# Cross-attention and a 4-bit feed-forward: another load order, two heads to one turn of Q, the last exponentials at once, and a correction added by GpSimd

### Which function is being tuned?

```python
def _L0_xattn_ref(q, k, v, Wc, bc):
    ...
    scores = jnp.einsum('bghsd,bgtd->bghst', qh, kh) * scale
    probs = jax.nn.softmax(scores, axis=-1)
    out = jnp.einsum('bghst,bgtd->bghsd', probs, vh)
    out = out.transpose(0, 3, 1, 2, 4).reshape(b, s, D_MODEL)
    return out @ Wc.T + bc
...
def _L0_ffn_ref(x, W1, b1, W2, b2, s_act1, s_act2):
    ...
    x_q = fake_quant(x, s1, SIGNED_MIN, SIGNED_MAX)
    ...
    h = jnp.einsum('bsd,fd->bsf', x_q, W1_q) + b1_q
    h_q = fake_quant(jax.nn.relu(h), s2, UNSIGNED_MIN, UNSIGNED_MAX)
    ...
    out = jnp.einsum('bsf,df->bsd', h_q, W2_q) + b2_q
    return out
x = x + _L0_xattn_ref(_layernorm(x, axis=-1), ctx_512, ctx_512, L0_xattn_Wc, L0_xattn_bc)
x = x + _L0_ffn_ref(_layernorm(x, axis=-1), L0_ffn_W1, L0_ffn_b1, L0_ffn_W2, L0_ffn_b2, L0_ffn_s_act1, L0_ffn_s_act2)
```

### Which lines change?

Of the loads, V's first part goes behind the first maxima; the bias of the projection and x's batches 8 to 11 go ahead of them. The turns of Q for batches 1 and 2 go ahead of the second half of the scores. From batch 8 on, Q is packed with two heads in 32 columns: two turns in place of four, maxima from two products of 256 columns (keys of both heads with zeros between, KP, 1 MB more to load) in place of four of 128, and four DMAs per batch that shift each pair's second head into a place of its own in QT. For batches 14 and 15 the exponentials' scores of all four groups are issued together. COR is scaled and kept in fp32 on 128 partitions, GpSimd adds it to X1 once per batch, and the bf16 product is left out. Three small operations on the weight scales go from DVE to ScalarE, and b2 is loaded to all partitions.

```diff
+        CORRECT = {10: range(0, 2), 11: range(2, 5), 12: range(5, 9), 13: (9,)}
+        CORRECT.update({p: (p - 4,) for p in range(14, NB + 4)})
...
+            if b >= PAIRED:
+                if t is Q:
+                    return Q[:, b % RING, 0:HG // 2, :, :]
...
+            def load_pairs(c, a, b):
+                sp.dma_start(KP[:, a - PAIRED:b - PAIRED, :, :], kp[:, a - PAIRED:b - PAIRED, :, :]).then_inc(kp_in[c], 16)
+            def shift(b):
+                r = b % RING
+                sp.wait_ge(qts_done, b + 1)
+                for g in range(G):
+                    sp.dma_start(QT[32 * g:32 * g + HD, r, 1::2, :], QT[32 * g + HD:32 * g + 32, r, 0::2, :]).then_inc(shifted[r], 16)
             def loads(p):
...
             def loads(p):
                 if p == 0:
-                    sp.dma_start(BC[:, :], bc.rearrange("(a n) -> a n", a=1).to_broadcast([S, D])).then_inc(bc_in, 16)
-                    load_x(4)
...
+                if p == 4:
+                    load_pairs(0, PAIRED, 12)
...
+                if p == 6:
+                    load_pairs(1, 12, NB)
...
             load_x(0)
             load_k(0)
             load_x(1)
             load_x(2)
             load_k(1)
             load_x(3)
-            load_v(0)
+            sp.dma_start(BC[:, :], bc.rearrange("(a n) -> a n", a=1).to_broadcast([S, D])).then_inc(bc_in, 16)
+            load_x(4)
...
+                if b >= PAIRED:
+                    sp.wait_ge(shifted[r], 16 * G * ((b - PAIRED) // RING + 1))
...
+                if PAIRED <= p + 1 < NB:
+                    shift(p + 1)
...
             def correction():
                 pool.wait_ge(tot_done, 1)
-                pool.tensor_copy(COR[:, :], TOT[:, :]).then_inc(cor_done, 1)
+                pool.tensor_scalar(COR[:, :], TOT[:, :], SC[:, SS + 1:SS + 2], 0.0, ALU.mult, ALU.add).then_inc(cor_done, 1)
                 pool.wait_ge(cor_done, 1)
-                pool.tensor_tensor(RES[:, :], TOT[:, :], COR[:, :], ALU.subtract).then_inc(cor_done, 1)
-                pool.wait_ge(cor_done, 2)
-                pool.tensor_copy(COR[32:64, :], RES[32:64, :]).then_inc(cor_done, 1)
-                pool.wait_ge(cor_done, 3)
-                pool.tensor_copy(MID[64:96, :], RES[64:96, :]).then_inc(cor_done, 1)
-                pool.wait_ge(cor_done, 4)
-                pool.tensor_tensor(COR[64:96, :], RES[64:96, :], MID[64:96, :], ALU.subtract).then_inc(cor_done, 1)
-                pool.wait_ge(cor_done, 5)
+            def add_correction(b):
+                pool.wait_ge(ya_done, b + 1)
+                pool.tensor_tensor(X1[:, b, :], X1[:, b, :], COR[:, :], ALU.add).then_inc(xc_done, 1)
             def rstd2(b):
...
+                for b in CORRECT.get(p, ()):
+                    add_correction(b)
...
-            def scales_of_sums():
-                small(vec.tensor_scalar(SC[:, SW:SW + 2], AMAX[:, :], 1.0 / QMAX, 1.0, ALU.mult, ALU.mult), 5)
-                small(vec.tensor_tensor(SC[:, SS:SS + 2], SA[:, :], SC[:, SW:SW + 2], ALU.mult), 6)
-                vec.tensor_tensor(SC[:, CH:CH + 1], SC[:, SS:SS + 1], SC[:, RSA + 1:RSA + 2], ALU.mult).then_inc(scales, 1)
+            def one_over_scales():
+                dve.wait_ge(ss_done, 2)
                 vec.reciprocal(SC[:, RSS:RSS + 2], SC[:, SS:SS + 2]).then_inc(scales, 1)
...
             def result(k):
                 dve.wait_ge(o_done, k + 1)
+                dve.wait_ge(xc_done, k + 1)
                 vec.scalar_tensor_tensor(out=X[:, k, :], in0=o_bank(k), scalar=SC[:, SS + 1:SS + 2],
...
-                row_max(p, 0)
                 if p in FIRST_PAIR:
                     quantise(FIRST_PAIR[p])
+                row_max(p, 0)
...
+                    sc.copy(QT[:, b % RING, 0::2, :], P_QT[:, 0:2 * S].rearrange("p (j s) -> p j s", j=HG // 2)).then_inc(qts_done, 1)
...
+            def scales_of_sums():
+                sc.activation(SC[:, SW:SW + 2], AMAX[:, :], ACT.Copy, scale=1.0 / QMAX).then_inc(sw_done, 1)
+                act.wait_ge(sw_done, 1)
+                for w in range(2):
+                    sc.activation(SC[:, SS + w:SS + w + 1], SC[:, SW + w:SW + w + 1], ACT.Copy, scale=SA[:, w:w + 1]).then_inc(ss_done, 1)
+                act.wait_ge(ss_done, 2)
+                sc.activation(SC[:, CH:CH + 1], SC[:, SS:SS + 1], ACT.Copy, scale=SC[:, RSA + 1:RSA + 2]).then_inc(ch_done, 1)
...
-                for hh in range(HG):
+                for hh in range(HG if b < PAIRED else HG // 2):
                     last = tr(P_QT[:, hh * S:(hh + 1) * S], Q[:, b % RING, hh, :, :].rearrange("p g d -> p (g d)"), IDF[:, :])
...
+            def s_max_pair(b, g, j):
+                rows = slice(32 * g, 32 * g + 32)
+                return mm(P_S[:, g, 2 * j * S:2 * (j + 1) * S], QT[rows, b % RING, 2 * j, :],
+                          KP[rows, b - PAIRED, :, :].rearrange("p h t -> p (h t)"),
                           start=True, stop=True, tile_position=(32 * g, 0))
...
+            def last_exponents(b):
+                pe.wait_ge(nm_row[b % RING], rows_in(b))
+                pe.wait_ge(red_done, 2 * NB)
+                pe.wait_ge(pr_done, 2 * b)
+                for g in (2, 3, 0, 1):
+                    last = s_exp(b, g)
+                    if g in (3, 1):
+                        last.then_inc(sexp_done, 1)
...
+                        for pair in range(HG // 2):
+                            for g in (2 * j, 2 * j + 1):
+                                last = s_max_pair(p, g, pair)
...
-                mm(o_bank(k), low_half(HM[:, place, f, a:a + S]), W2T[:, f, :], start=(f == 0), stop=False)
+                last = mm(o_bank(k), low_half(HM[:, place, f, a:a + S]), W2T[:, f, :], start=(f == 0), stop=(f == NF - 1))
                 if f == NF - 1:
-                    mm(o_bank(k), ONES[:, :], COR[:, :], start=False, stop=True).then_inc(o_done, 1)
+                    last.then_inc(o_done, 1)
...
+                if p < 2:
+                    q_turn(p + 1)
...
+                if p >= 2 and there(p + 1):
                     q_turn(p + 1)
...
-            scores(NB, 0)
+            last_exponents(14)
             attend(13, 4)
             turn(2)
-            scores(NB, 1)
             hidden(16)
             whole(4, 14)
             project(13)
             hidden(17)
-            scores(NB + 1, 0)
+            last_exponents(15)
             attend(14, 5)
             hidden(18)
-            scores(NB + 1, 1)
             hidden(19)
             whole(5, 15)
             project(14)
...
```

More of the change, by code:

```diff
@@ L3, with xattn_ffn @@
 from contextlib import ExitStack
-def xattn_ffn(nc, x, kt, v1, wct, bc, w1t, b1, w2t, b2, s_act1, s_act2, out):
+def xattn_ffn(nc, x, kt, kp, v1, wct, bc, w1t, b1, w2t, b2, s_act1, s_act2, out):
     f32, bf16 = mybir.dt.float32, mybir.dt.bfloat16
@@ L22, in xattn_ffn @@
     RING = 4
+    PAIRED = 8
     EPS = 1e-5
@@ L41, in xattn_ffn @@
         KT = sb("KT", [128, NB, S], f32)
+        KP = sb("KP", [128, NB - PAIRED, 2, S], f32)
         V1 = sb("V1", [S, NB, G, 32], f32)
@@ L96, in xattn_ffn @@
         W2T = sb("W2T", [128, NF, D], bf16)
[L99 to L104, removed]
+        ONES = sb("ONES", [128, 128], bf16)
+        TOT = sb("TOT", [128, D], f32)
+        COR = sb("COR", [128, D], f32)
         WARM = sb("WARM", [128, 1], f32)
@@ L129, in chunk @@
             return next(c for c, (i, j) in enumerate(chunks) if i <= b < j)
+        shifted = [sem(f"shifted{i}") for i in range(RING)]
+        kp_in = [sem("kp_in0"), sem("kp_in1")]
         x_in = [sem(f"x_in{c}") for c in range(len(CX))]
@@ L147, in xattn_ffn @@
         square_ready = sem("square_ready")
+        xc_done = sem("xc_done")
         ya_done, yb_done, yr_done = sem("ya_done"), sem("yb_done"), sem("yr_done")
@@ L152, in xattn_ffn @@
         amax_done, amt_done, mx_done, mxb_done, amb_done = (sem(n) for n in ("amax_done", "amt_done", "mx_done", "mxb_done", "amb_done"))
+        sw_done, ss_done, ch_done = sem("sw_done"), sem("ss_done"), sem("ch_done")
         scales, wm_done, wq_done, warm_done = sem("scales"), sem("wm_done"), sem("wq_done"), sem("warm_done")
         cs_done, tot_done, cor_done, bias_steps = sem("cs_done"), sem("tot_done"), sem("cor_done"), sem("bias_steps")
-        one_zeroed, ones_ready, b2_zeroed, amx_zeroed = (sem(n) for n in ("one_zeroed", "ones_ready", "b2_zeroed", "amx_zeroed"))
+        ones_ready, amx_zeroed = sem("ones_ready"), sem("amx_zeroed")
         sent = [sem("sent0"), sem("sent1")]
@@ L217, in heads @@
         def heads(t, b):
+            if b >= PAIRED:
+                if t is Q:
+                    return Q[:, b % RING, 0:HG // 2, :, :]
+                return X[:, b, :].rearrange("p (g j e) -> p j g e", g=G, j=HG // 2)
             if t is Q:
@@ L248, in load_v @@
                 sp.dma_start(V1[:, a:b, :, :], v1[:, a:b, :, :]).then_inc(v_in[c], 16)
+            def load_pairs(c, a, b):
[5 more added lines that the diff above has]
```

(66 more changed lines are left out.)

### What did one profiled run look like?

How to read it: one execution, slowest core, us unless ns; L and a number is a source line. 1 busy time by engine, 2 the same in 40 slices (tenths; PEclk the granted TensorE clock), 3 DMA queues, 4 the chain that set the end, 5 groups by cost and what they waited for, 6 DMA issues and landing times.

```text
span 142.4 us, 3484 instructions
## 1 busy us (share of the span) xinstructions
PE 126.5 (89%) x1188; PEld 79.7 (56%) x1188; DVE 115.2 (81%) x232; ACT 89.8 (63%) x152; POOL 84.8 (60%) x189
## 2 busy tenths in 40 slices
PE   7999929878876899998998999999999999999691
PEld 2476525546535475645574775748453535777470
DVE  4488968999899998799799997999999467864253
ACT  4136637929583979877595476556677575667660
POOL 3571199999998688888878572343528161680000
PEclk9999999999999999999999999999999999999999
DMA  3993886140005000000000010100100101111213
GB/s 107 299 275 115 263 328 207 9 143 14 1 1 153 2 1 7 1 1 1 6 1 2 3 43 2 44 25 14 33 13 5 37 0 41 35 50 62 74 44 111
DMA packets 7928, 9.15 MB, mean 64 GB/s; under 512 B 3171, under 2 KB 5862, under 8 KB 7910
## 3 DMA queue, kind: packets, MB, share of 16 engines
q1 hardware_dynamic: 5868, 6.56, 14.4%
q10 hardware_dynamic: 2042, 2.37, 5.7%
HBM read 6.69 MB, written 2.10 MB: 62 GB/s over the span
## 4 chain that ended last, share of the span: by engine, by line
PE 54%; DVE 19%; issue 8%; ACT 6%; POOL 5%; DMA 3%; SPq 1%; POOLq 0%; DVEq 0%; ACTq 0%
PE P_S L766 9%; PE P_PJ L833 7%; PE P_S L771 7%; DVE NMAX L496 7%; PE P_AT L820 6%; PE P_H L867 5%; PE P_AT L877 5%; DMA QT<-NMT 3%; PE P_PJ L919 3%; PE P_QT L761 3%; PE P_S L877 3%; DVE AS L519 2%; PE P_QT L867 2%; DVE HM L538 2%; DVE ON L523 2%
## 5 line engine op out<-in xcount | busy, mean ns | idle before, releaser
L632 ACT ACTIVATE PR<-P_S 128x1024 f32<-128x1024 f32 x32 | 32.7, 1022 | 17.7 <-PE P_S L771 17.5
L496 DVE TENSOR_REDUCE NMAX<-P_S 128x8 f32<-128x1024 f32 x32 | 38.5, 1209 | 5.5 <-PE P_S L766 5.3
L771 PE MATMUL P_S<-QT,KT 32*128 32x512 f32 x128 | 36.1, 637 | 6.7 <-DVE NMAX L496 4.0
L766 PE MATMUL P_S<-KT,QT 32*128 32x128 f32 x512 | 36.0, 282 | 0.5 <-ACT QT L637 0.5
L766 PEld LDWEIGHTS P_S<-KT,QT 32*128 32x128 f32 x512 | 30.5, 186 | 2.2 <-ACT QT L637 2.0
L667 ACT ACTIVATE HF<-P_H,B,SC 128x512 f32<-128x512 f32 (+1 forms) x24 | 16.9, 706 | 11.4 <-PE P_H L867 11.1
L771 PEld LDWEIGHTS P_S<-QT,KT 32*128 32x128 f32 x128 | 9.9, 183 | 20.3 <-issue 16.9
L378 POOL TENSOR_SCALAR VE<-MV,SC 128x1 f32<-128x1 f32 x16 | 6.2, 384 | 22.6 <-DVE MV L514 21.8
L833 PE MATMUL P_PJ<-WCT,ONT 128*128 128x256 f32 x64 | 17.2, 392 | 1.5 <-DVE ONT L529 1.5
L538 DVE TENSOR_SCALAR HM<-HF 128x1024 f32<-128x1024 f32 (+2 forms) x22 | 12.4, 568 | 7.2 <-ACT HF L667 3.9
L820 PE MATMUL P_AT<-PR,V 128*32 128x512 f32 x128 | 17.0, 604 | 0.1
(11 more groups left out here) (114 smaller groups left out, 202.6 us busy)
## 6 DMA issues: line engine op xcount, KB each, us to landing
out_x<-X SPq DMA_DIRECT2D x16, 128.0 KB, 1.8
X<-in_x SPq DMA_DIRECT2D x3, 512.0 KB, 5.3
W1R<-in_w1t ACTq DMA_DIRECT2D x2, 512.0 KB, 5.8
W2R<-in_w2t ACTq DMA_DIRECT2D x2, 512.0 KB, 5.5
QT<-NMT SPq DMA_DIRECT2D x63, 2.0 KB
V<-in_v SPq DMA_DIRECT2D x2, 256.0 KB, 4.7
KT<-in_kt SPq DMA_DIRECT2D x1, 512.0 KB, 3.7
V<-in_v SPq DMA_DIRECT2D x1, 512.0 KB, 3.8
```

The costliest lines, as they stand in the source:

```text
L496: vec.tensor_reduce(NMAX[:, b % 2, 2 * HG * j:2 * HG * (j + 1)].rearrange("p (g h) -> p g h", h=HG), P_S[:, 2 * j:2 * j + 2, :].rearrange( ...
L632: sc.activation(PR[:, b % 2, 2 * j:2 * j + 2, :], P_S[:, 2 * j:2 * j + 2, :], ACT.Exp).then_inc(pr_done, 1)
L766: return mm(P_S[:, g, hh * S:(hh + 1) * S], QT[rows, b % RING, hh, :], KT[rows, b, :], start=True, stop=True, tile_position=(32 * g, 0))
L771: return mm(P_S[:, g, :], KT[rows, b, :], QT[rows, b % RING, :, :].rearrange("p h s -> p (h s)"), start=True, stop=True, tile_position=(32 ...
```

### How long did it take before?

| | before |
|---|---|
| median of 3 runs | 144.87 us (144.73 to 146.46) |
| profiled execution, its own time | 144.25 us |
| its span in the profile | 142.4 us |
| TensorE (PE) busy | 126.5 us, 89% |
| VectorE (DVE) busy | 115.2 us, 81% |
| ScalarE (ACT) busy | 89.8 us, 63% |
| GpSimd (POOL) busy | 84.8 us, 60% |
| share of PE in the chain that ended last | 54% |
| share of DVE in it | 19% |
| bytes moved by DMA | 9.15 MB |

### What happened to the run time?

New time over old: 0.962, so faster.

The changed kernel takes 139.93 us (median of 4 runs, 139.21 to 139.97) where the kernel before, beside it, takes 144.97 us: a ratio of 0.962 with a 95% interval of 0.9548 to 0.9691. A second set of runs gave 139.26 us and 0.966 (0.9596 to 0.9724). Ratios leave out runs over 1.5% above the fastest of the same kernel, which ran at a lower granted clock wherever it is on record; the profiled execution with the last exponentials put back is one of them, so its times are compared only behind period 15.

The account below looks back on a forecast made before the run. Bounds in turn: maxima queued behind loads, DVE and GpSimd to about 55 us, PE from 80 us. Savings of 1.7 + 1.3 + 1.3 + 1.1 = 5.4 us, less 0.3 us, gave 5.1 us: 139.8 us, range 137.0 to 142.6 us.

Parts of the forecast that it names:

- The start: At 15 to 20 us, PE's wait for maxima behind 640 KB of loads shrinks with the new load order: 1.7 us.
- The turns of Q: In the full pipeline, two turns fewer save 0.22 us at some six places on the chain: 1.3 us.
- the paired maxima: They stream as many columns as before and lie beside the exponentials' products: counted as nothing.
- The product and GpSimd's additions: About twelve of sixteen COR products on the chain, 0.11 us each, save 1.3 us; GpSimd's 16 additions give back 0.3 us.
- The rival: In periods 10 to 12 nine additions bunch up on GpSimd, delaying results, turns and maxima: 6.6 us lost, 146.1 us total.
- The last exponentials: At 115.43 us, one half, 1.06 us long, disappears into the other groups' products; batch 14's half saves nothing: 1.1 us.

### Why was the prediction right in its time and wrong in parts of its sum?

The forecast was 139.8 us (137.0 to 142.6), and the changed kernel took 139.93 us. The gain has no single cause. Its largest part is the earlier load of the projection's bias, for which GpSimd waits ahead of its first additions: with that one load of 128 KB put back behind the first maxima, the kernel takes 141.49 us in place of 139.26 us, 2.2 us more (1.6 us against a first set of runs at 139.93 us). Then come fewer turns of Q (1.46 us when undone), less work on DVE and an earlier attention in period 5 (1.41 us), the product left out (0.94 us) and the last exponentials (0.66 us, from the traces).

Undone one by one these cost 6.7 us; the change brings 5.0 to 5.4 us by the medians of the two sets, and about 4.4 us when only runs at a full granted clock are compared. Each undoing measures one part with all the others in place, and the limit passes from engine to engine: GpSimd holds 5% of the chain that ended last before and 20% after, TensorE 54% and 36%. Between batches 10 and 15, for example, pairs and product cost 1.15 + 0.64 = 1.79 us singly, and the change gained 1.29 us there. Two smaller parts were not undone alone: the earlier load of x's batches 8 to 11, and the quantisation that now stands ahead of the row maxima in periods 9 and 11.

- **The start was sized about right, for a wrong reason.** The prediction took 1.7 us from a wait of TensorE for maxima that lay in a queue behind 640 KB of loads. The start is worth 2.0 us (141.23 us with load order and early turns put back). But TensorE's wait of 2.5 us in the trace of the kernel before did not come back: it waited 0.6 us for a DMA of maxima with the old load order, 0.6 us with the early turns undone as well, and 0.8 us with the bias alone late, and these kernels still took 141.42, 141.23 and 141.49 us. The engine that lost time was GpSimd: it waited 7.23 us for the projection's bias when that load alone was late. In the changed kernel it still stands 4.64 us in that stretch, behind ScalarE's squares; the difference of some 2.6 us is what it has almost no gap to make up afterwards, and its last operation on the biases of the feed-forward starts 2.31 us later. The row that said so stood in the prediction's own evidence: GpSimd's additions of x and bias had 6.1 us of idle time before them, ended by the bias's DMA. It was read for the cost of an addition only.
- **The early turns were not counted at all.** Without them, but with the new load order, the kernel took 141.75 us: TensorE waits 1.64 us for the first maxima and then runs at a granted clock of 0.50 from about 17 to 24 us. The new load order gives nothing without them, nor they without it.
- **Period 5 was left out of the sum.** Three operations on one or two elements per partition held DVE from 41.26 to 42.49 us, where DVE had no idle time before its next reduction, and a small turn stood in front of the attention that DVE needed. With both put back the kernel took 140.67 us. The prediction named DVE and GpSimd as the pace of this stretch and did not apply that to the work that leaves DVE.
- **The turns of Q were sized right:** 1.3 us forecast, 1.46 us measured (1.15 us in the trace between batches 10 and 15). That the paired maxima would give nothing of their own fits the traces: half a period's scores on TensorE stand 1.11 us ahead of the attention with four products per group (84.70 to 85.81 us in the timeline) and 1.08 us with two (83.19 to 84.27 us).
- **The product and GpSimd's additions were right in their sum:** 1.3 less 0.3 us forecast, 0.94 us measured; the two were undone only together. The rival, in which GpSimd falls behind and the results wait, did not come about. The 16 additions take 11.4 us of GpSimd, and no wait of DVE's results for GpSimd is among DVE's waits from 66 us on.
- **The last exponentials were sized too high:** 1.1 us forecast, 0.66 us measured. The half left TensorE's chain as forecast, but DVE's divide then stood ahead of the projection, which gave back about 0.4 us. Four groups at once take 1.07 us, two took 1.06 us. The Trainium skill, "TensorE: Matmul & The Clock Gate", section "Part 3: Packing small matmuls — row/col tiling", says that small products at different tile positions of the array run concurrently; these rows agree.
- **The clock was not in the sum.** The kernel before took 143.44 to 144.75 us at a mean granted clock of 0.997 or more and 144.5 to 146.62 us at 0.972 to 0.988; the changed kernel kept 0.995 to 1.000 in all eight runs. Some 0.6 to 1.0 us of the measured gain goes with that.

So that the time came out within 0.2 us is luck in part: period 5 and the clock, which the sum left out, stand for about 1.4 us and 0.6 to 1.0 us, and against them stand the exponentials, 0.4 us too high, and terms that do not add up in full.

### What carries over to other kernels?

Early idle time of an engine that later runs without a gap can be owed to the end: here GpSimd's 7.23 us wait for 128 KB cost 2.2 us of the total, as 4.64 us of idle time remained when the load came early. When a load is moved ahead, look for every engine that waits for it and for what now lies behind it, and read the idle column of a row as well as its cost. Small operations on the engine that sets the pace are worth counting one by one, and a saving on one engine's chain should be checked against the engine that is next.

### What did the runs show of the hardware?

- The start of one and the same kernel varied by 1.07 us between two traces: the first row maxima started at 8.15 and 7.65 us, and the first maxima's DMA took 2.81 and 2.32 us to land. Of this, 0.94 us was still there at the end. The first trace against the trace before showed a gain of 0.12 us at batch 4, where undoing the whole start cost 2.0 us by the medians.
- With the early turns of Q put back, TensorE's granted clock fell to 0.50 at about 17 us, behind a wait of 1.64 us, and was back at 1.00 at 24 us. With waits of 0.2 and 0.7 us in the two traces of the changed kernel it stayed at 1.00, but with the last exponentials in halves it fell at about 17.5 us behind a wait of 0.7 us. So the length of that wait does not settle it, and what does is open. In that kernel the fall went with 2.0 to 2.9 us: 142.22 and 143.0 us against 140.09 and 140.21 us.
- On DVE, three operations on 128x2, 128x2 and 128x1 took 0.16, 0.53 and 0.55 us in the kernel before, and the same three 0.52, 0.46 and 0.17 us with period 5 put back; a reciprocal of 128x2 beside them took 0.15 us in both. So the length does not belong to the operation, and why some were so slow was not tried.
